# Edge features, weight fold, step list and tables prepared in one first block; three stored feature parts in place of nine

### What does this kernel compute?

```python
alpha = jnp.einsum('ehd,hd->eh', h_src, a_src) + jnp.einsum('ehd,hd->eh', h_dst, a_dst)
enc = jax.nn.relu(edge_attr @ edge_W.T + edge_b).reshape(-1, H, D)
alpha = alpha + jnp.sum(enc * h_dst, axis=-1)
alpha = jnp.where(alpha >= 0, alpha, 0.2 * alpha)
...
out = jax.ops.segment_sum(h_src * attn[..., None], dst, num_segments=n)
...
xn = _layernorm(x, axis=-1)
x = x + _L0_gnn_ref(xn, ...) + _L0_mix_ref(xn[None], ...)[0]
x = x + _L0_ffn_ref(_layernorm(x, axis=-1)[None], ...)[0]
```

### Which lines change?

The blocks for the feature split, the fold, the steps and the tables become one block, `prepare`, ahead of the node pass. The features are loaded and split in two halves. Each of the three feature parts is stored once (12 rows in DRAM in place of 36), and the edge scores' loads read those 12 rows three times into 36 partitions. Small tables go through the ScalarE queue. The starts of the steps are read back at the head of the edge sums. One count per window that no later code reads is dropped.

```diff
@@ -136,56 +136,33 @@
-def fold_attention_weights(nc, t, r):
...
-def make_steps(nc, t, r, ph, tiles=GT, count=STEPS):
...
+def prepare(nc, t, r, ph):
...
+        cols = lambda h: slice(h * HL, (h + 1) * HL)
         @block.sync
         def _(sp):
+            eaT = t["eaT"].rearrange("f (a l) -> (f a) l", a=A)
+            sp.dma_start(w[:, :], t["ew"]).then_inc(w_in, 16)
+            for h in range(2):
+                sp.dma_start(x[:, cols(h)], eaT[:, cols(h)]).then_inc(x_in[h], 16)
+            sp.dma_start(raw[:, :], t["last"]).then_inc(steps_in, 16)
+            sp.dma_start(sidx[:, :], t["c_sidx"]).then_inc(steps_in, 16)
+            sp.dma_start(gcol[:, :], t["c_gcol"]).then_inc(steps_in, 16)
+            sp.dma_start(first[:, :], t["first"].rearrange("o (w k) -> (o w) k", w=NW)).then_inc(tabs_in, 16)
+            sp.dma_start(drow[:, :, :], t["dst_row"].rearrange("o (w k n) -> (o w) k n", w=NW, n=W)).then_inc(tabs_in, 16)
+            sp.dma_start(firsts[:, :], t["first"].broadcast_to([NX, groups])).then_inc(tabs_in, 16)
+            sp.dma_start(lasts[:, :], t["final"].broadcast_to([NX, groups])).then_inc(tabs_in, 16)
+            sp.dma_start(r.headsel[:, :], t["c_headsel"]).then_inc(fold_in, 16)
+            sp.dma_start(a_col[:, :, :], t["a_col"].rearrange("(k p) n -> p k n", p=P)).then_inc(fold_in, 16)
+            sp.dma_start(w_nat[:, :, :], t["w"].rearrange("(k p) n -> p k n", p=P)).then_inc(fold_in, 16)
+            sp.dma_start(r.jcol[:, :], t["c_jcol"]).then_inc(fold_in, 16)
+            sp.dma_start(r.wall[:, :, H:CX], t["wT"].rearrange("(k p) n -> p k n", p=P)).then_inc(fold_in, 16)
+            sp.dma_start(r.ident[:, :], t["c_ident"]).then_inc(fold_in, 16)
+            sp.dma_start(r.jrow[:, :], t["c_jrow"]).then_inc(fold_in, 16)
+            sp.dma_start(r.valid[:, :], t["c_valid"]).then_inc(fold_in, 16)
+            part = lambda n: t["d_ea"][n * EF:(n + 1) * EF, :].rearrange("f (a l) -> (f a) l", a=A)
+            for n, done in enumerate((hi_s, mid_s, lo_s)):
+                sp.wait_ge(done, 1)
+                for j in range(3):
+                    k = 3 * n + j
+                    sp.dma_start(t["d_ew"][k * EF:(k + 1) * EF, :], ws[:, n, :]).then_inc(out_s, 16)
+                for h in range(2):
+                    sp.wait_ge(done, 2 + h)
+                    sp.dma_start(part(n)[:, cols(h)], xs[:, n, cols(h)]).then_inc(out_s, 16)
+            sp.wait_ge(out_s, 15 * 16)
+            sp.wait_ge(fold_in, 8 * 16)
+        @block.gpsimd
+        def _(pool):
+            pool.wait_ge(at_s, 1)
+            pool.sem_inc(r.pool_hold, 1)
+            nc.gpsimd.indirect_dma_start(xrow[:, :], None, t["dst_row"].rearrange("o (k n) -> (o k) n", n=W),
+                                         bass.IndirectOffsetOnAxis(at_u[:, 0:1], 0)).then_inc(r.xrow_in, 16)
+            pool.wait_ge(r.xrow_in, 16)
+        @block.scalar
+        def _(act):
+            act.wait_ge(w_in, 16)
+            nc.scalar.copy(ws[:, 0, :], w[:, :]).then_inc(hi_s, 1)
+            for h in range(2):
+                act.wait_ge(x_in[h], 16)
+                nc.scalar.copy(xs[:, 0, cols(h)], x[:, cols(h)]).then_inc(hi_s, 1)
+            act.wait_ge(rest_s, 1)
+            nc.scalar.copy(ws[:, 1, :], w1[:, :]).then_inc(mid_s, 1)
+            for h in range(2):
+                act.wait_ge(rest_s, 2 + h)
+                nc.scalar.copy(xs[:, 1, cols(h)], x1[:, cols(h)]).then_inc(mid_s, 1)
+            act.wait_ge(start_s, 1)
+            act.dma_start(t["d_start"].rearrange("(w c) -> w c", c=chunks), start_int[:, :]).then_inc(laid, 16)
+            act.wait_ge(loc_s, 1)
+            act.dma_start(t["d_w0"].rearrange("(w k) -> w k", w=NW), w0[:, :]).then_inc(laid_w0, 16)
+            act.wait_ge(at_s, 2)
+            act.dma_start(t["d_num"].rearrange("(w k) -> w k", k=1), num[:, :]).then_inc(laid_num, 16)
+            act.wait_ge(laid_w0, 16)
+            act.dma_start(ph.w0[:, :], t["d_w0"][None, :]).then_inc(tables_in, 16)
+            act.wait_ge(laid_num, 16)
+            act.dma_start(ph.num[:, :], t["d_num"][None, :]).then_inc(tables_in, 16)
+            act.wait_ge(loc_s, 2)
+            act.dma_start(t["d_loc"].rearrange("(w k n) -> w k n", w=NW, n=W), loc8[:, :, :]).then_inc(laid, 16)
+            act.wait_ge(xloc_s, 1)
+            act.dma_start(t["d_xloc"].rearrange("(w n) -> w n", n=W), xloc8[:, :]).then_inc(laid, 16)
+            act.wait_ge(laid, 48)
+            act.wait_ge(tables_in, 32)
         @block.vector
         def _(dve):
+            V = nc.vector
             link = Link(dve, link_s)
+            dve.wait_ge(steps_in, 48)
+            link(V.memset(ones[:, :], 1.0))
+            link(V.tensor_scalar(win[:, :], raw[:, :], 7, None, ALU.arith_shift_right))
+            link(V.tensor_copy(winf[:, :], win[:, :]))
+            link(V.tensor_tensor(start[:, :], winf[:, :], gcol[:, :], ALU.add))
             for c in range(chunks):
+                V.tensor_scalar(begun[:, c, :], sidx[0:NW, :], start[:, c:c + 1], None, ALU.is_ge).then_inc(begun_s, 1)
+            V.tensor_copy(start_int[:, :], start[:, :]).then_inc(start_s, 1)
+            dve.wait_ge(hi_s, 1)
+            V.tensor_tensor(w1[:, :], w[:, :], ws[:, 0, :], ALU.subtract).then_inc(rest_s, 1)
+            for h in range(2):
+                dve.wait_ge(hi_s, 2 + h)
+                V.tensor_tensor(x1[:, cols(h)], x[:, cols(h)], xs[:, 0, cols(h)], ALU.subtract).then_inc(rest_s, 1)
+            dve.wait_ge(fold_in, 8 * 16)
+            for k in range(KC):
+                for side in range(2):
+                    V.tensor_scalar(a_diag[:, k, side, :], r.headsel[:, k * H:(k + 1) * H], a_col[:, k, side:side + 1], None,
+                                    ALU.mult).then_inc(diag_s, 1)
+            dve.wait_ge(tabs_in, 64)
+            link(V.tensor_scalar(w0[:, :], first[:, :], 7, None, ALU.arith_shift_right))
+            dve.sem_inc(loc_s, 1)
+            link(V.tensor_copy(w0f[:, :], w0[:, :]))
+            link(V.tensor_scalar(w0f[:, :], w0f[:, :], float(P), None, ALU.mult))
...
+            link(V.tensor_copy(at_u[:, :], at[:, :]))
+            dve.sem_inc(at_s, 1)
+            link(V.tensor_copy(num[:, :], at[:, :]))
+            dve.sem_inc(at_s, 1)
+            link(V.tensor_scalar(dup[:, :], cnt[:, 0:1], cnt[:, 1:2], 16384.0, ALU.is_equal, ALU.mult))
+            link(V.tensor_tensor(dup[:, :], dup[:, :], lim[:, 0:1], ALU.subtract))
+            dve.wait_ge(mid_s, 1)
+            V.tensor_tensor(ws[:, 2, :], w1[:, :], ws[:, 1, :], ALU.subtract).then_inc(lo_s, 1)
+            for h in range(2):
+                dve.wait_ge(mid_s, 2 + h)
+                V.tensor_tensor(xs[:, 2, cols(h)], x1[:, cols(h)], xs[:, 1, cols(h)], ALU.subtract).then_inc(lo_s, 1)
+            link(V.tensor_tensor(loc[:, :, :], drow[:, :, :], w0f[:, :, None].broadcast_to([NW, G, W]), ALU.subtract))
+            V.tensor_scalar(loc8[:, :, :], loc[:, :, :], 255.0, None, ALU.min).then_inc(loc_s, 1)
+            dve.wait_ge(r.xrow_in, 16)
+            link(V.tensor_scalar(xloc[:, :], xrow[:, :], dup[:, 0:1], None, ALU.add))
+            link(V.tensor_scalar(under[:, :], xloc[:, :], 0.0, 32768.0, ALU.is_lt, ALU.mult))
+            link(V.tensor_tensor(xloc[:, :], xloc[:, :], under[:, :], ALU.add))
+            V.tensor_scalar(xloc8[:, :], xloc[:, :], 255.0, None, ALU.min).then_inc(xloc_s, 1)
+            dve.wait_ge(wa_s, 1)
+            V.tensor_copy(r.wall[:, :, 0:H], wa[:, :, 0:H]).then_inc(wall_s, 1)
+            V.tensor_copy(r.wall[:, :, CX:CX + H], wa[:, :, H:2 * H]).then_inc(wall_s, 1)
             dve.wait_ge(acc_s, 1)
             for a in range(2):
+                link(V.tensor_scalar(gs[:, a * half:(a + 1) * half], acc[:, a, 0:half], float(groups - 1), None, ALU.min))
...
         @block.tensor
         def _(pe):
@@ -246,6 +350,12 @@
                     last = nc.tensor.matmul(acc[:, a, 0:half], ones[:, :], begun[:, c, a * half:(a + 1) * half],
                                             start=(c == 0), stop=(c == chunks - 1))
             last.then_inc(acc_s, 1)
+            pe.wait_ge(diag_s, 4)
+            for k in range(KC):
+                for j in range(KC):
+                    last = nc.tensor.matmul(wa[:, k, :], w_nat[:, j, k * P:(k + 1) * P], a_diag[:, j, :, :],
+                                            start=(j == 0), stop=(j == KC - 1))
+            last.then_inc(wa_s, 1)
...
-def make_tables(nc, t, r, ph):
...
                 sp.dma_start(dl8[:, b, 0:BW], t["d_loc"][None, bass.ds(i * BW, BW)].broadcast_to([P, BW])).then_inc(dl_in[b], 16)
                 sp.dma_start(dl8[:, b, BW:BW + W], t["d_xloc"][None, bass.ds(i * W, W)].broadcast_to([P, W])).then_inc(dl_in[b], 16)
-                sp.dma_start(ea[:, b, 0:BW], t["d_ea"][:, bass.ds(i * BW, BW)]).then_inc(dl_in[b], 16)
-                e = sp.value_load(ph.num[0:1, bass.ds(i * 2, 1)], min_val=0, max_val=T // GT - 1)
```

(212 more changed lines are left out.)

### Where does the old version spend its time?

One profiled execution on the slowest core, in us unless ns is written; L12 is line 12 of the kernel. 1 busy time (PEld: TensorE's weight loads), 2 busy tenths in 40 slices (PEclk: granted clock), 3 DMA queues, 4 the chain that ended last, 5 costly groups with the idle time before them and its releaser, 6 DMA issues. The chain is left out here.

```text
span 5026.1 us, 92228 instructions
## 1 busy us (share of the span) xinstructions
PE 3949.6 (79%) x19772; PEld 2693.8 (54%) x19772; DVE 3896.7 (78%) x8129; ACT 1746.7 (35%) x5265; POOL 2110.0 (42%) x2374
## 2 busy tenths in 40 slices
PE   3999577657777778777777358888888877799999
PEld 2666456423333333333333135666666657688888
DVE  3666588777888888888888888999999999344445
ACT  2444122145665656565665230000000002222222
POOL 1555588657777777777777000000000006122222
PEclk9999799777888888898888569999999995799999
DMA  5555687668998989898999126766655544211111
GB/s 200 198 197 199 199 272 270 213 210 294 295 313 292 313 285 315 281 316 282 310 301 297 64 80 207 207 201 190 182 175 172 164 138 154 69 38 38 38 38 36
DMA packets 430768, 1010.45 MB, mean 201 GB/s; under 512 B 68261, under 2 KB 291042, under 8 KB 416650
## 3 DMA queue, kind: packets, MB, share of 16 engines
q1 hardware_dynamic: 355162, 795.11, 47.9%
q0 software_dynamic: 75312, 212.14, 13.7%
HBM read 670.19 MB, written 336.85 MB: 200 GB/s over the span
## 5 line engine op out<-in xcount | busy, mean ns | idle before, releaser
L1168 POOL DMA_INDIRECT edge_ex<-d_h,score_sring x1344 | 1281.8, 954 | 444.4 <-issue 406.2
L1598 PE MATMUL sum_p_o<-sum_x,sum_mm 128*128 128x264 f32 x3936 | 998.0, 397 | 179.6 <-DVE sum_x L1568 148.6
L1328 PE MATMUL score_p_hd<-score_hw,score_mt 128*128 128x264 bf16 x4704 | 811.7, 319 | 339.3 <-ACT score_pr L1255 242.2
L1598 PEld LDWEIGHTS sum_p_o<-sum_x,sum_mm 128*128 128x128 f32 x3936 | 709.7, 190 | 467.9 <-issue 372.2
L1193 DVE TENSOR_TENSOR score_pr<-score_rel,score_p_hd 128x512 f32<-128x512 f32 x980 | 671.8, 686 | 227.0 <-PE score_p_hd L1328 161.4
L1328 PEld LDWEIGHTS score_p_hd<-score_hw,score_mt 128*128 128x128 bf16 x4704 | 449.7, 109 | 665.9 <-ACT score_pr L1255 241.7
L1249 ACT ACTIVATE score_rel<-score_p_enc 128x512 f32<-128x512 f32 x980 | 585.0, 598 | 245.5 <-PE score_p_enc L1317 234.1
L1707 POOL TENSOR_TENSOR acc_acc<-acc_acc,edge_ex 128x256 f32 (+1 forms) x98 | 79.0, 838 | 1376.3 <-DMA edge_ex<-d_x 1376.3
L1568 DVE TENSOR_TENSOR sum_x<-sum_hg,edge_ex 128x1024 f32 x492 | 599.5, 1219 | 5.6 <-SPq L1526 3.1
L1200 DVE TENSOR_REDUCE score_red<-score_pr 128x16 f32<-128x544 f32 x784 | 557.7, 711 | 0.1
L1317 PE MATMUL score_p_enc<-score_ew,score_ea 36*128 36x256 bf16 x1960 | 429.2, 304 | 62.7 <-DVE score_mt L1185 50.6
(11 more groups left out here) (263 smaller groups left out, 5530.1 us busy)
## 6 DMA issues: line engine op xcount, KB each, us to landing
d_g<-edge_ex SPq DMA_DIRECT2D x98, 2112.0 KB, 6.8
sum_hg<-d_g SPq DMA_DIRECT2D x392, 528.0 KB, 3.7
score_hw<-d_hw SPq DMA_DIRECT2D x392, 198.0 KB
score_dl<-d_loc SPq DMA_DIRECT2D x98, 256.0 KB
edge_ex<-d_h,score_sring POOLq DMA_INDIRECT x1344
d_hw<-node_hsp SPq DMA_DIRECT2D x14, 1386.0 KB, 6.8
score_hwx<-d_hw SPq DMA_DIRECT2D x98, 198.0 KB
node_x<-in_x SPq DMA_DIRECT2D x16, 896.0 KB, 5.9
```

Of the source, the lines that this page charges most:

```text
L1168: nc.gpsimd.indirect_dma_start(hg[:, k, j, :], None, t["d_h"][:, :], bass.IndirectOffsetOnAxis(sring[:, k, j:j + 1], 0)).then_inc(gat[k], 16)
L1328: last = nc.tensor.matmul(p_hd[:, v, k, 0:CX], mt[:, z, e:e + P], table, start=(part == 0), stop=(part == 2))
L1598: last = nc.tensor.matmul(p_o[:, u, 0:CX], mm[:, v, k, :], x[:, v, k, :], start=(k == 0), stop=(k == GT - 1))
```

### How fast was the old version?

| | before |
|---|---|
| median of 3 runs | 5026.13 us (5022.55 to 5027.56) |
| profiled execution, its own time | 5027.44 us |
| its span in the profile | 5026.1 us |
| PE busy | 3949.6 us (79%) |
| DVE (VectorE) busy | 3896.7 us (78%) |
| ACT (ScalarE) busy | 1746.7 us (35%) |
| POOL (GpSimd) busy | 2110.0 us (42%) |
| moved by DMA, whole span | 1010.45 MB, mean 201 GB/s |
| moved by DMA from 1100 to 2700 us (inside the edge scores) | 480.36 MB, mean 300 GB/s |

### Did it help?

Run time went down by 0.61%.

The changed kernel takes 4992.93 us (median, 4990.89 to 4999.27), the kernel before 5024.72 us in the same runs; the ratio is 0.9939 (95% interval 0.9926 to 0.9953). It is faster, by 32 us where 59 had been forecast, and the time lies 1 us above the forecast's range. The profiled execution took 4993.12 us, its span is 4991.8 us.

The account below looks back on a forecast made before the run. The prediction saw two gaps in which the rest of the kernel waits, VectorE setting the first block's length. Terms -41.5 + 2.8 - 20.5 summed to -59 us, giving 4967 us, range 4945 to 4992.

Parts of the forecast that it names:

- The gap between mixer and scores: Between mixer and edge scores: steps and tables run alone; the scores' loads would follow the mixer directly, -41.5 us.
- The starts' read at the head of the edge sums: Edge sums: reading the starts moves ahead of their first load, returning at most +2.8 us.
- The first block: Before the node pass: work added, six of nine part stores dropped, VectorE sets length, ending near 44 us, -20.5 us.
- The edge scores: Edge scores: 98 loads keep their 144 KB each, only the source is 12 rows read thrice; no change expected.
- the strongest way to a slower kernel: Edge-score loads: outer dimension 3 uses 3 of 16 DMA engines, 2.1 us per block, about 5170 us; slower had chance 0.04.

### Why was the prediction wrong in size?

**The main cause.** The change made the kernel faster, 4992.93 us, because two stretches in which everything else waited shrank by 59.6 us together; it gave back 22 us in the edge scores, because the feature loads there were written with the repeat of 3 as their outermost dimension. With the same 12 rows read thrice but the 12 outermost, the same program took 4971.05 us, 0.9881 of the kernel before (0.9864 to 0.9897) in place of 0.9939 (0.9926 to 0.9953), and its score stage 1732.8 us, against 1754.7 with the 3 outermost and 1732.7 before the change. The forecast was 4967 us, from 4945 to 4992, so the time lies just above it: the direction and, nearly, the gains were right, one term of the sum was missing.

**The gap between mixer and scores: right.** The forecast took off the whole 41.5 us between the mixer's end and the scores' first load. The scores' first loads now go out at 979.76 us, directly behind the mixer, and with the nine stored parts put back the kernel still took 4986.9 us.

**The starts' read at the head of the edge sums: too dear.** Priced at 2.8 us at most. In the changed kernel the first load of the sums goes out 1.3 us after the block's first issue, which is now the read of the starts; before the change it was 0.4 us: about 0.9 us more. All behind the scores costs 1.4 us. First the kernel before, then the changed one:

```profile
2950.42 0.34 SPq L1521 DMA_DIRECT2D sum_dst<-in_dst_col  x1
2950.81 1.15 SPq L1535 DMA_DIRECT2D sum_hg<-d_g  x2
```

```profile
2915.47 0.29 SPq L1533 DMA_DIRECT2D sum_start<-d_start  x1
2915.82 0.36 SPq L1534 DMA_DIRECT2D sum_dst<-in_dst_col  x1
2916.75 0.80 SPq L1549 DMA_DIRECT2D sum_hg<-d_g  x2
```

**The first block: right size, and only in part the right reason.** Forecast: VectorE ends near 44 us, 20.5 us won. Measured: VectorE's last instruction ends at 44.8, the node pass's first load goes out at 46.75 us, 18.1 us won. The forecast took VectorE to set the length. It does so only as long as three feature parts are stored: in the changed kernel the DMA engines were only 18% busy in the last 6.8 us before VectorE ended. With nine parts stored in the same merged block VectorE ended at 48.16 us and the node pass began at 61.93; from 48.2 to 57.0 us the DMA engines were 99% busy at 412 GB/s, so there it was the feature stores. Most of the block's gain thus comes from having fewer stores: with nine of them merging saved 2.9 us, three stored parts without merging 11.7, both together 18.1.

**The edge scores: the step that failed.** The forecast put this stage at nothing, since the loads keep their size, and it grew by 22.0 us. What happened, a spread over 3 DMA engines in place of many, stood in the forecast only as the strongest way to a slower kernel, with 5170 us, and slower had a chance of 0.04. That mechanism was right; it was left out of the sum, and its price was wrong.
- How likely: the loads' shape is in the diff. The count of packets under 512 B shows the engines, if each engine of a load adds one: it rises by exactly 98 x 2 x 9 = 1,764 when the 12 rows are put outermost, and by 98 x 2 x 33 = 6,468 with three loads of 12 rows in place of each, which only 12 and 3 engines fit. With the plain loads of 36 rows and nine stored parts put back it rises by 1,956, which is the same 1,764 and 16 for each of 12 more stores. So the load of 36 rows had run on 12 engines, not on the 16 of the forecast, with 12 KB each in place of its 9.
- The Trainium skill states this outright. Its page "DMA: Bandwidth & Descriptors", section "Why a DMA increments its semaphore by 16 and not by 1", says that a DMA runs on the largest number up to 16 that divides the slowest dimensions of both sides; its section "Rules for kernel authors" names a leading broadcast of c copies, for c under 16, as confined to at most c engines. The packet counts here agree: 12 for 36 rows, 3 for three times 12.
- How dear: 2.1 us per block had been charged in full, 203 us in all. The loads did come late: ScalarE's widening of the target table, which waits for a block's five loads together, waited 119.0 us in place of 26.7, and 81 times in place of 27. With the 12 outermost it waited 42.1 us. But of these 92 us only 22.0 came through to the stage, 0.22 us per block. Beside them another wait shrank: PE's weight loads waited 17.4 us for the node rows in place of 106.6 (102.5 with the 12 outermost). That the one wait hides the other is read from these rows and was not tested.

**The rival that fell.** The thrice-read load also holds SyncE's queue longer, 0.83 in place of 0.36 us, twice per block, some 92 us of issuing in all. With the 12 outermost it held the queue 0.88 us and the stage took 1732.8 us; with three separate loads of 12 rows, four issues more per block, it took 1732.8 us too. So in these two kernels the issue time costs the stage nothing. Reading the same DRAM rows thrice costs nothing either: both of those kernels do it. Nor is it the clock that was granted to TensorE: its mean over the stage was 0.84 of full speed both with three loads of 12 rows (1732.8 us) and with the thrice-read load put alone into the kernel before (1751.1 us).

**Not separated.** Whether the loads are late only because three engines carry 48 KB each of the large load, or also because these three carry other transfers of the same stage more slowly, wasn't tried.

### What carries over to other kernels?

Before a load is rewritten with a repeat, look at which dimension comes outermost: here the repeat belonged inside, the long dimension outside. Check it afterwards by the number of small packets and by the issue and wait rows of that one load, since the mean DMA share in tenths of that stage doesn't show it (0.85 to 0.94 before, 0.86 to 0.93 after). When work moves out of a gap, price the gap in full, and price what the change does to each repeated transfer separately: 0.22 us in each of 98 blocks took back more than the 18.1 us that the whole first block had gained. And a wait that grew by 92 us cost 22 here: look for the waits that shrink beside it.

### What did the runs show of the hardware?

- The number of packets under 512 B moved as if each DMA engine that a transfer uses adds one: 1,764 more with 12 rows outermost in place of 3, 6,468 more with three loads of 12 rows, 1,956 more with 36-row loads and 12 more stores. Engine counts of 12 and 3 for the loads and 16 for the stores give all three exactly.
- A load's issue on SyncE took 0.36 us in the median with a source of two dimensions (36 rows) and 0.83 to 0.88 us with three dimensions, whichever was outermost.
- Three engines in place of twelve for 180 of the 5,300 KB or so that each block moves (513.93 MB over some 97 blocks, 144 and 36 KB of it features) made the stage 1.3% longer in the changed kernel, and 1.1% in the kernel before with that change alone (1751.1 against 1732.7 us).
